# Largest values by TensorE and VectorE instead of GpSimd, and a softmax split over four engines

### What is the reference?

```python
q, k, v = ln(x) @ Wq + bq, ctx @ Wk + bk, ctx @ Wv + bv
scores = where(mask == 0, -1e9, q @ k.T / sqrt(32))     # per head, 512 x 77
x = x + tanh(g_xattn) * (softmax(scores) @ v @ Wo + bo)
gate, up = ln(x) @ (w_gate / 127).T, ln(x) @ (w_up / 127).T
x = x + tanh(g_ffn) * ((silu(gate) * up) @ (w_down / 127).T)
```

### Which lines change?

The largest values over all partitions are now taken by a small matmul against the identity into a bank of TensorE's output memory (each partition then holds all 128 values) and a VectorE reduction. Two biases join the arrays so treated. The loads of `bv` and the gates come behind those of `x` and `wq`. GpSimd's clearing of the low parts is halved and spread over the first sequence's slots, and the split of `wd` moves into slots 12 and 13. In the softmax, GpSimd adds the negated largest value in place, ScalarE takes the exponential of two tiles (128x1232) in one instruction, and VectorE sums and inverts, for two tiles together.

```diff
-AMAX_ORDER = [WK, CX, WQ, WV, WG, WU, WO, WD]
+
+
+GROUPS = [(WK, WQ + 1), (WV, WV + 1), (WG, WG + 1), (WU, WU + 1), (WO, WO + 1), (WD, WD + 1)]
+GROUP_OF = {WQ: 0, WV: 1, WG: 2, WU: 3, WO: 4, WD: 5}
+READY = [5, 6, 7, 8, 9, 10]
...
-SPLIT_STEPS = {1: [(WG, 2)], 2: [(WG, 3)], 4: [(WU, 0)], 5: [(WU, 1), (WU, 2)], 6: [(WU, 3)], 7: [(WO, 0)]}
+SPLIT_STEPS = {1: [(WG, 2)], 2: [(WG, 3)], 4: [(WU, 0)], 5: [(WU, 1), (WU, 2)], 6: [(WU, 3)], 7: [(WO, 0)],
+               12: [(WD, 0), (WD, 1)], 13: [(WD, 2), (WD, 3)]}
+CLEAR_STEPS = {0: [(0, 0), (0, 1)], 4: [(1, 0)], 6: [(1, 1)], 9: [(2, 0)], 10: [(2, 1)]}
...
+        def across_bank(g):
+
+
+            if g < 2:
+                return sc[:, :, :].rearrange("p t (n s) -> p (t n) s", s=P)
+            return big[2][:, :].rearrange("p (n s) -> p n s", s=P)
...
             for dst, src in ((bq_sb, bq), (bk_sb, bk)):
-                sp.dma_start(dst[:, :], src).then_inc(small_loaded, 16)
+                sp.dma_start(dst[:, :], src).then_inc(bias_loaded, 16)
+            load_x(0)
+            sp.dma_start(pt_sb[:, :, :], wq.rearrange("(k p) n -> p k n", p=P)).then_inc(wq_loaded, 16)
             sp.dma_start(bv_sb[:, :], bv.partition_broadcast(P)).then_inc(small_loaded, 16)
             sp.dma_start(gates[:, 0:1], g_xattn.partition_broadcast(P)).then_inc(small_loaded, 16)
             sp.dma_start(gates[:, 1:2], g_ffn.partition_broadcast(P)).then_inc(small_loaded, 16)
-            load_x(0)
-            sp.dma_start(pt_sb[:, :, :], wq.rearrange("(k p) n -> p k n", p=P)).then_inc(wq_loaded, 16)
             sp.dma_start(wv_sb, wv.rearrange("(k p) n -> p k n", p=P)).then_inc(wv_loaded, 16)
...
+            def centre(b, c, r):
+                pool.wait_ge(nmax_done, 2 * (KD * b + c) + r + 1)
+                for t in (2 * r, 2 * r + 1):
+                    p3 = prob[:, c % 2, t, :].rearrange("p (h s) -> p h s", h=HPC)
+                    ins = pool.tensor_tensor(p3, p3, nmax[:, c % 2, t, :].unsqueeze(2).to_broadcast((P, HPC, CT)),
+                                             ALU.add)
+                ins.then_inc(centred, 1)
+
             def normalise(b, c, t):
-                pool.wait_ge(rsum_done, KD * TT * b + TT * c + t + 1)
+                pool.wait_ge(rsum_done, 2 * (KD * b + c) + t // 2 + 1)
                 p3 = prob[:, c % 2, t, :].rearrange("p (h s) -> p h s", h=HPC)
                 pool.tensor_tensor(p3, p3, rsums[:, c % 2, t, :].unsqueeze(2).to_broadcast((P, HPC, CT)),
                                    ALU.mult).then_inc(prob_done, 1)
...
-            def largest_of_all(n):
-
-                pool.wait_ge(amax_done, AMAX_ORDER.index(n) + 1)
-                if n == WD:
-                    pool.partition_all_reduce(gmax_q[:, :], amax_q[:, :], P,
-                                              bass.bass_isa.ReduceOp.max).then_inc(gmax_done, 1)
-                else:
-                    pool.partition_all_reduce(gmax[:, n:n + 1], amax[:, n:n + 1], P,
-                                              bass.bass_isa.ReduceOp.max).then_inc(gmax_done, 1)
+            def clear(n, half):
+                lo = (wg_lo, wu_lo, wd_lo)[n]
+                count = lo.shape[1] // 2
+                pool.memset(lo[:, count * half:count * (half + 1), :], 0.0).then_inc(lo_cleared, 1)
...
+                            centre(b, c, 0)
+                        if s == score_slot(b)[c] + 2:
+                            centre(b, c, 1)
...
                             low_values(V_STEPS[s])
-                        for n, quarter in LARGEST_STEPS.get(s, []):
-                            if n != WD or quarter == 3:
-                                largest_of_all(n)
-                        if s == max(V_STEPS) + 1:
-                            pool.wait_ge(v_done, B)
-                            pool.memset(wd_lo[:, :, :], 0.0).then_inc(lo_cleared, 1)
+                        for n, half in CLEAR_STEPS.get(s, []):
+                            if n == 0 and half == 0:
+                                pool.wait_ge(k_first, 1)
+                                pool.wait_ge(k_stored, 16)
+                            if n == 2 and half == 0:
+                                pool.wait_ge(v_done, B)
+                            clear(n, half)
...
-            largest_of_all(WK)
-            largest_of_all(CX)
-            pool.wait_ge(b_amax_done, 1)
-            pool.partition_all_reduce(gmax_b[:, :], amax_b[:, :], P, bass.bass_isa.ReduceOp.max).then_inc(b_gmax_done, 1)
             layernorm_scale1(0)
-            for n in (WQ, WV, WG):
-                largest_of_all(n)
-
-            pool.wait_ge(k_first, 1)
-            pool.wait_ge(k_stored, 16)
-            pool.memset(wg_lo[:, :, :], 0.0).then_inc(lo_cleared, 1)
-            pool.memset(wu_lo[:, :, :], 0.0).then_inc(lo_cleared, 1)
...
-            def exps(b, c, t):
-                act.wait_ge(nmax_done, 2 * (KD * b + c) + t // 2 + 1)
-                for j in range(HPC):
-                    cols = prob[:, c % 2, t, CT * j:CT * (j + 1)]
-                    ins = act.activation(cols, cols, ACT.Exp, bias=nmax[:, c % 2, t, j:j + 1],
-                                         accum_out=psums[:, c % 2, t, j:j + 1])
-                ins.then_inc(exp_done, 1)
+            def exps(b, c, r):
+                act.wait_ge(centred, 2 * (KD * b + c) + r + 1)
+                two = prob[:, c % 2, 2 * r:2 * r + 2, :]
+                act.activation(two, two, ACT.Exp).then_inc(exp_done, 1)
...
+            def global_largest(g):
+                first, end = GROUPS[g]
+                dve.wait_ge(across_done, g + 1)
+                dve.tensor_reduce(gmax[:, first:end], across_bank(g)[:, 0:end - first, :], AX.X,
+                                  ALU.max).then_inc(gmax_done, 1)
+                dve.wait_ge(gmax_done, g + 1)
+
             def weight_scales(n):
-                dve.wait_ge(gmax_done, AMAX_ORDER.index(n) + 1)
-                if n == WD:
-                    dve.tensor_reduce(gmax[:, n:n + 1], gmax_q[:, :], AX.X, ALU.max).then_inc(gmax_done, 1)
-                    dve.wait_ge(gmax_done, len(AMAX_ORDER) + 1)
+                global_largest(GROUP_OF[n])
                 scales(n, gmax[:, n:n + 1])
...
             def value_scales():
 
+                dve.wait_ge(small_loaded, 48)
                 dve.tensor_reduce(v_bound[:, 0:1], bv_sb[:, :], AX.X, ALU.max,
                                   apply_absolute_value=True).then_inc(bound_done, 1)
-                dve.wait_ge(gmax_done, AMAX_ORDER.index(WV) + 1)
+                global_largest(GROUP_OF[WV])
...
-            def invert_sums(b, c, t):
-                i = KD * TT * b + TT * c + t + 1
+            def invert_sums(b, c, r):
+                i = 2 * (KD * b + c) + r + 1
+                two = slice(2 * r, 2 * r + 2)
+                p4 = prob[:, c % 2, two, :].rearrange("p t (h s) -> p t h s", h=HPC)
                 dve.wait_ge(exp_done, i)
-                dve.reciprocal(rsums[:, c % 2, t, :], psums[:, c % 2, t, :]).then_inc(rsum_done, 1)
+                dve.tensor_reduce(psums[:, c % 2, two, :], p4, AX.X, ALU.add).then_inc(sum_done, 1)
+                dve.wait_ge(sum_done, i)
+                dve.reciprocal(rsums[:, c % 2, two, :], psums[:, c % 2, two, :]).then_inc(rsum_done, 1)
...
+            weight_scales(WQ)
             apply_layernorm1(0)
-            weight_scales(WQ)
...
+            def across(g):
+
+                first, end = GROUPS[g]
+                pe.wait_ge(amax_done, READY[g])
+                if g > 0:
+                    pe.wait_ge(gmax_done, g)
+                if g == 2:
+                    pe.wait_ge(q_copied, 1)
+                for n in range(first, end):
+                    mm = pe.matmul(across_bank(g)[:, n - first, :], amax[:, n:n + 1].to_broadcast((P, P)), ident[:, :],
+                                   start=True, stop=True)
+                mm.then_inc(across_done, 1)
...
                     query_chunk(b, c)
+                if isinstance(b, int) and b == 0:
+                    across(GROUP_OF[WV])
+                    pe.wait_ge(gmax_done, GROUP_OF[WV] + 1)
                 scores(b, 0, 0)
+                if isinstance(b, int) and b == 0:
+                    across(GROUP_OF[WG])
...
+                    if not swiglu:
+                        for n, quarter in LARGEST_STEPS.get(s, []):
+                            if n != WD or quarter == 3:
+                                across(GROUP_OF[n])
...
+            across(GROUP_OF[WQ])
```

More of the change, by code:

```diff
@@ L65 @@
 HALF = B // 2
-WQ, WV, WO, CX, WG, WU, WD, WK, VB, QB, KB = range(11)
+WK, CX, QB, KB, WQ, WV, WG, WU, WD, WO, VB = range(11)
 HI_ORDER = [WQ, WG, WU, WO, WD]
 SCALE_ORDER = [WQ, QB, KB, VB, WG, WU, WO, WD]
-AMAX_ORDER = [WK, CX, WQ, WV, WG, WU, WO, WD]
+GROUPS = [(WK, WQ + 1), (WV, WV + 1), (WG, WG + 1), (WU, WU + 1), (WO, WO + 1), (WD, WD + 1)]
+GROUP_OF = {WQ: 0, WV: 1, WG: 2, WU: 3, WO: 4, WD: 5}
+READY = [5, 6, 7, 8, 9, 10]
 V_STEPS = {0: 1, 1: 2, 2: 3, 4: 4, 5: 5, 7: 6, 8: 7}
```

(65 more changed lines are left out.)

### What did one profiled run look like?

How to read it: one execution, slowest core, us unless ns; L and a number is a source line. 1 busy time by engine, 2 the same in 40 slices (tenths; PEclk the granted TensorE clock), 3 DMA queues, 4 the chain that set the end, 5 groups by cost and what they waited for, 6 DMA issues and landing times.

```text
span 916.4 us, 13708 instructions
## 1 busy us (share of the span) xinstructions
PE 797.5 (87%) x3840; PEld 365.6 (40%) x3840; DVE 585.0 (64%) x1162; ACT 508.2 (55%) x1545; POOL 328.4 (36%) x367
## 2 busy tenths in 40 slices
PE   6486141098999999999999999999999999998998
PEld 4232010044444444444444444444444444443443
DVE  4662538365767676867686767676767776765341
ACT  1364365066962896289628962896279617961330
POOL 1034124322443244424442444244424442452230
PEclk9797675589999999999999999999999999999999
DMA  7391635242456345634563456345634563443001
GB/s 256 68 395 48 193 72 127 53 87 67 89 101 156 90 92 98 156 90 92 97 157 90 92 96 159 90 92 94 160 90 92 94 160 92 92 81 84 20 1 47
DMA packets 236439, 98.74 MB, mean 108 GB/s; under 512 B 213384, under 2 KB 219128, under 8 KB 236280
## 3 DMA queue, kind: packets, MB, share of 16 engines
q1 hardware_dynamic: 234536, 93.96, 44.2%
q10 hardware_dynamic: 1872, 4.41, 1.5%
HBM read 36.46 MB, written 11.54 MB: 52 GB/s over the span
## 4 chain that ended last, share of the span: by engine, by line
PE 78%; DVE 6%; issue 6%; DMA 4%; POOL 2%; ACT 2%; SPq 1%; DVEq 0%; POOLq 0%; ACTq 0%
PE big L1177 54%; PE big L1330 18%; PE sc L1177 5%; PE aux L1263 2%; DVE amax L799 2%; DMA xa<-in_x 1%; DMA stage_a<-in_wg_t 1%; ACT prob L651 1%; SPq L365 1%; DVE stats L889 1%; POOL wg_lo L600 1%; POOL wu_lo L601 1%; DVE amax_q L1009 1%; DVE xa L901 0%; DVE p L967 0%
## 5 line engine op out<-in xcount | busy, mean ns | idle before, releaser
L530 POOL TENSOR_TENSOR stage_a<-stage_b,stage_a 128x512 f16<-128x512 f32 x96 | 111.2, 1158 | 292.1 <-ACT stage_a L684 292.1
L1177 PE MATMUL big<-xt,wg_hi 128*128 128x512 f16 x768 | 182.9, 381 | 6.0 <-DMA xt<-xn 3.9
L1177 PE MATMUL big<-xt,wu_hi 128*128 128x512 f16 x768 | 181.7, 379 | 1.4 <-issue 1.4
L651 ACT ACTIVATE prob<-prob,nmax 128x77 f32<-128x77 f32 x512 | 176.1, 349 | 9.2 <-DVE nmax L958 9.2
L1330 PE MATMUL big<-wd_hi,stage_a 128*128 128x512 f16 x768 | 169.5, 379 | 0.0
L979 DVE SCALAR_TENSOR_TENSOR stage_b<-stage_b,big 128x512 f32<-128x512 f32 x96 | 65.7, 684 | 108.6 <-ACT stage_b L677 108.6
L1177 PEld LDWEIGHTS big<-xt,wu_hi 128*128 128x128 f16 x768 | 74.0, 98 | 95.1 <-issue 8.0
L1330 PEld LDWEIGHTS big<-wd_hi,stage_a 128*128 128x128 f16 x768 | 74.0, 98 | 93.2 <-issue 5.5
L1177 PEld LDWEIGHTS big<-xt,wg_hi 128*128 128x128 f16 x768 | 75.3, 98 | 88.5 <-issue 8.4
L661 ACT ACTIVATE p<-prob 128x616 f16<-128x616 f32 x128 | 91.1, 715 | 35.2 <-POOL prob L518 31.8
L518 POOL TENSOR_TENSOR prob<-prob,rsums 128x308 f32<-128x308 f32 x128 | 93.9, 753 | 23.2 <-issue 14.0
(11 more groups left out here) (124 smaller groups left out, 994.0 us busy)
## 6 DMA issues: line engine op xcount, KB each, us to landing
xa<-in_x SPq DMA_DIRECT2D x9, 1024.0 KB, 5.4
out<-x SPq DMA_DIRECT2D x28, 256.0 KB, 2.2
stage_a<-in_wg_t SPq DMA_DIRECT2D x1, 3072.0 KB, 11.6
stage_b<-in_wu_t SPq DMA_DIRECT2D x1, 3072.0 KB, 21.8
stage_a<-in_wd_t SPq DMA_DIRECT2D x1, 3072.0 KB, 11.3
x<-in_x SPq DMA_DIRECT2D x12, 256.0 KB, 2.8
x<-in_x ACTq DMA_DIRECT2D x12, 256.0 KB, 2.7
wd_lo<-in_ctx_t SPq DMA_DIRECT2D x2, 616.0 KB, 7.3
```

The source lines that it names most:

```text
L530: pool.tensor_tensor(h_lo[:, m, :], hf[:, m % 2, :], h_hi[:, m, :], ALU.subtract).then_inc(h_lo_done, 1)
L651: ins = act.activation(cols, cols, ACT.Exp, bias=nmax[:, c % 2, t, j:j + 1], accum_out=psums[:, c % 2, t, j:j + 1])
L1177: mm = pe.matmul(bank, lhs, rhs, start=(n == 0), stop=(n == len(pairs) - 1))
```

### How fast was the old version?

| what | value |
|---|---|
| median of three runs | 917.64 us (917.28 to 921.02) |
| the profiled execution, and its span | 918.17 us, 916.4 us |
| TensorE busy | 797.5 us, 87% |
| VectorE busy | 585.0 us, 64% |
| ScalarE busy | 508.2 us, 55% |
| GpSimd busy | 328.4 us, 36% |
| GpSimd's multiply in the softmax, 128x308 | 753 ns each, 128 of them |
| VectorE's largest of 128x616 for 8 rows and heads | 795 ns each |
| VectorE busy, 60 to 180 us | 7.33, 12.04, 8.19, 10.49, 16.47 and 8.59 us in stretches of 20 us |
| TensorE busy, 160 to 180 us | 0.00 us |

### What happened to the run time?

The edit saved 2.5% of the run time.

The changed kernel takes 895.23 us (894.39 to 895.96, four runs) against 917.46 us for the kernel before, timed beside it: a ratio of 0.9751, with a 95% interval of 0.9731 to 0.9771. That is 22 us off. The profiled execution has a span of 893.7 us, 22.7 us less than before.

What follows compares the result with a forecast made beforehand. TensorE was taken to bound the kernel from the second sequence on, GpSimd's chain the first 184 us. Gains of 13 + 24 + 4 - 4 = 37 us gave about 881 us, range 868 to 894.

Steps and rivals of the forecast that it cites:

- the time would come from the first sequence, before the matmuls close up: First 184 us: all 37 us of gain arise there; later sequences, bounded by TensorE, gain nothing from the softmax change.
- the loss of 6 us per sequence: Seven sequences: GpSimd's new softmax step delays later engines, TensorE loses 6 us in each, ending near 923 us; slower: chance 0.03.
- GpSimd's partition reductions and the changes between them and ordinary work were the price: First 184 us: GpSimd's waits of 5.83 to 7.24 us come from changing between partition reduction and ordinary work.
- the 45 us: First 184 us: GpSimd's two weight-array clearings and its waits around reductions add up to 45 us, not all recovered.
- 13 of the first 17 us: First block of GpSimd's chain, two clearings (10 us) and the wait behind them (7 us): 13 us counted as gain.
- 24 of the later 27: GpSimd's waits around the reductions for WU and WO and for WD, 27 us: 24 us counted as gain.
- 4 us for shorter exponentials: First sequence: shorter exponentials on ScalarE give some 4 us more.
- 4 us against them for VectorE: Between 61 and 180 us: VectorE, 63 us busy, becomes the limit with 6 us of new sums; 4 us taken off.
- the delay of the value scales behind the first queries: Until WG's largest value, near 61 us: value scales waiting behind query matmuls give back what the earlier query scale gains.
- the missing 15: Whole kernel: the shortfall of the measured 22 us gain against the forecast 37 us.
- clearing in halves, in idle slots: First sequence: GpSimd clears the low weight parts in halves in idle slots, so the two clearings (10 us) leave the chain.
- VectorE would become the limit: Between 61 and 180 us: VectorE, 63 us busy plus 6 us of new sums, then limits the kernel.

### Why was the prediction right in its direction and wrong in its size?

**That the time would come from the first sequence, before the matmuls close up: right in the main.** From the second sequence on, TensorE is busy 93.00 of 93 us in a sequence before and after, so the loss of 6 us per sequence that was named as the way to a slower kernel did not come. Of the 22.7 us of span, 19.3 come before the first projection (184.17 to 164.85 us).

**That GpSimd's partition reductions and the changes between them and ordinary work were the price: right.** GpSimd stood 6.78, 7.15, 6.97, 5.83 and 7.24 us at these points of the chain before. After the change no such wait is left: in the first 210 us GpSimd has 0.2 us of idle time that nothing in the profile ends. A largest value crosses the partitions in a matmul pair of 0.80 us and a VectorE reduction of 0.21 us. That these waits (34 us on the chain) are gone is the main cause of the 22 us gained. No run put the reductions back alone, so this rests on the two chains and on what the other parts of the change are seen to do. The softmax is not the source, since with the old one put back the kernel took 892.14 us, 25 us below the kernel before. With the loads in their new order the queries begin only 1.2 us earlier (43.55 against 44.75 us), and WG's search, also where no small matmul held it, began at 54.2 us as before. The split of `wd`, moved ahead of the projection, is itself on the chain there (1.56 us); it began at 185.36 us before, so it can have a share only in the 3.4 us behind the projection's start, and that share is open. The clearing of WU's low part (5.16 us) left the chain as well.

The Trainium skill, GPSIMD Engine Reference, section 1.1 "Terminology", tells of loadable kernel libraries for GpSimd, brought into its instruction memory by DMA at run time. That would fit the waits on both sides of a reduction. The traces show the waits and that they go with the reductions; what fills them they do not show, and no packet of the DMA queues that the profile calls "instruction" falls in any of the five.

**How much of the 45 us would come through: wrong.** The clearings and the five waits on the chain add up to 44.4 us. The forecast took 13 of the first 17 us (two clearings and the wait behind them, up to WU's search), 24 of the later 27 (four waits around the reductions for WU and WO and for WD), and no change before WG's search (VectorE's reduction that looks for the largest value of `w_gate`): 37 us in all, as 4 us for shorter exponentials and 4 us against them for VectorE cancel. Measured were 8.2, 17.5, and a loss of 6.4 us, with 3.4 us gained behind the projection start that the sum did not have (1.2 of them in the 96 matmuls of projection and queries, 23.79 us before and 22.57 after, and 1.9 in TensorE's stands right behind, 2.07 and 1.44 us against 1.62). The step that failed is the one that set the delay of the value scales behind the first queries equal to what the earlier query scale gains (it gained 1.2 us, and the search came 6.4 us later), and that looked at no other of the new waits between TensorE and VectorE. In a kernel whose engines work in program order, each small matmul is also a wait of TensorE for VectorE, and all that stands behind it waits too.

- WV's small matmul stood behind 48 query matmuls (13.10 us). With it ahead of them the kernel took 890.16 us and not 895.23, and VectorE began its search of WG at 54.2 us and not at 60.66.
- The small matmuls for WU and WO stood ahead of value matmuls that need nothing from them. TensorE stood idle through the 6.53 us of VectorE's search of WU, then had 5.13 us of value matmuls to do, and VectorE waited for those. With the two moved behind the values the kernel took 889.80 us.
- With these two moves and WG's together it took 884.38 us: 10.9 us of the missing 15. WG's move added 0.4 us to the sum of the other two, and what it is worth by itself was not tried.

**That clearing in halves, in idle slots, would take the clearing off the path: wrong for WG's.** Its 5.19 us stood in the first slot between two steps of the first softmax, where the softmax had got a new step on GpSimd. Moved alone ahead of GpSimd's first low parts, it gave nothing (896.35 us): WU's search came 3.0 us earlier, and the 3 us were lost again behind it, where VectorE waited for value matmuls that took 6.12 us at a granted clock of 0.57 in place of 3.45 us at 1.00. Moved after TensorE's order was mended, it gave 3.0 us: 881.38 us.

**That 881 us is also the forecast is in part luck.** In that last kernel the stretch between the searches of WG and WU is 9.2 us shorter than before, against 13 forecast, and the one up to the projection 22.5 us, against 24; some 4.5 us come before and behind them, where the sum had nothing.

**That shorter exponentials would be worth 4 us in the first sequence, and VectorE's sums take off 4: the balance was too kind.** With the old softmax put back the kernel took 892.14 us, so the new one probably costs about 3 us (2.8 us show in the trace up to the projection, 164.85 against 162.07 us). This cost and that of the clearing need not be separate: with the old softmax put back, the clearing is off the chain of waits. The two were not undone together. ScalarE's busy time in a later sequence fell by 16 us in 93 and not by 25, because the accumulator reads overlap the activations: over the whole span it fell by 131.2 us, which is the 176.1 us of the old exponentials less the 44.9 us of the new, and the 97.9 us of reads do not show in it. TensorE bounds there, so that costs nothing.

**That VectorE would become the limit: not borne out at this level.** If its work alone had held the stretch, moving TensorE's matmuls could not have given 10.9 us.

What stays open is how much the lower clock of TensorE takes in the first sequence. The 48 query matmuls took 13.10 us at a granted clock of 0.50 in their first 4.5 us, where they had taken 10.5 us (44.75 to 55.27 us) at 1.00, but no run changed the clock alone.

### What carries over to other kernels?

When a value needed by one engine is moved to be made by an in-order engine that has a queue of its own, ask for each new wait what stands behind it in that queue and needs nothing of it, and put that work ahead. A step that is on the chain of waits can show no gain when only it is mended: here a clearing of 5.19 us was worth nothing alone and 3.0 us after another wait was mended. Relieving an engine that has slack where another is busy 93 of 93 us brings nothing, and what it adds to two others may cost where they are the path.

### What did the runs show of the hardware that was not expected?

A crossing of the partitions is cheap on TensorE and VectorE and was dear on GpSimd. A GpSimd reduction was at work for 0.4 us, but GpSimd stood up to 7.15 us before it, and 6.8 to 7.24 us before the next multiply, addition or low part behind it. Two things about these waits are not plain from their sum. A clearing right behind a reduction was not held: it began 0.20 us later, and the wait came behind the clearings. And where GpSimd stood idle anyway, the wait before the reduction did not show: one reduction began 0.14 us after VectorE's search had ended (101.11 us), behind 10.25 us of idle time. Lines of the chain before, then of GpSimd's instructions before:
```profile
60.88 0.38 POOL gmax L550
61.26 0.20 issue
```
```profile
78.75 2.26 POOL L523 TENSOR_TENSOR xt<-xt 77x512 f16<-77x512 f32 x2 [6.85 <-issue]
...
101.25 0.49 POOL L550 PARTITION_ALL_REDUCE gmax<-amax  x1 [10.25 <-DVE amax L799]
...
118.59 0.38 POOL L550 PARTITION_ALL_REDUCE gmax<-amax  x1 [7.39 <-issue]
```
The Trainium skill, GPSIMD Engine Reference, section 4.1 "Engine selection", names GpSimd for a reduction along the partitions; here a matmul of 0.80 us and a reduction of 0.21 us did it for one value per partition, and the measurement decides for this case.

Behind a longer idle stretch TensorE's matmuls ran at the lower clock and took longer. In the kernel before, value matmuls ran until 41.3 us, TensorE stood for 3.43 us (granted clock 1.00 in it), and the queries began at a granted clock of 1.00. In the changed kernel it stood for 12.59 us ahead of them and began at 0.50, which is 1.2 GHz. Two windows of the changed kernel, the first 4.5 us of the queries and the 8.7 us behind:
```profile
43.50:48.00 4.50, 4.45 (x11) 1.61 (x12) 0.00 (x0) 0.00 (x0) 0.00 (x0) 0.50 0.88 346
48.00:56.70 8.70, 8.70 (x40) 4.01 (x38) 0.00 (x0) 6.53 (x13) 0.00 (x0) 0.95 0.99 380
```
The Trainium skill, TensorE: Matmul & The Clock Gate, Part 1, tells of such a gated clock at half speed after idleness, and these rows agree: 0.50 behind the idle stretch, 0.95 after it.

VectorE's subtraction for the low part of the probabilities, on 128x308, took 521 ns on average before, 577 ns in the changed kernel and 500 ns with the old softmax put back. Nothing in it had changed. It was longest where GpSimd has the additional step of the softmax, but the cause was not tried.
